# Cross-attention and two transformer layers: one instruction block for both, one matmul group fewer in the hidden projection, terms in PSUM, new instruction orders

**Profiler page.** One profiled execution on the slowest core, in us unless ns is written; L12 is line 12 of the kernel. 1 busy time (PEld: TensorE's weight loads), 2 busy tenths in 40 slices (PEclk: granted clock), 3 DMA queues, 4 the chain that ended last, 5 costly groups with the idle time before them and its releaser, 6 DMA issues.

```text
span 824.7 us, 19698 instructions
## 1 busy us (share of the span) xinstructions
PE 768.1 (93%) x7120; PEld 669.2 (81%) x7120; DVE 626.0 (76%) x1735; ACT 572.6 (69%) x1401; POOL 538.3 (65%) x698
## 2 busy tenths in 40 slices
PE   4999999983798999999999999997999999999987
PEld 4777887762566889898998978896989889898877
DVE  5888888871687887878788787879787878868732
ACT  4467777763376777786877868795968777686934
POOL 4235555654575776767667786868786776868634
PEclk9899999998799999999999999999999999999999
DMA  4043352211000001000000302020201010010111
GB/s 142 13 100 103 91 154 102 61 48 39 0 1 27 1 26 41 14 28 14 27 14 27 116 1 66 14 96 15 72 1 52 2 52 27 27 54 1 40 39 39
DMA packets 44881, 36.81 MB, mean 45 GB/s; under 512 B 10301, under 2 KB 42737, under 8 KB 44785
## 3 DMA queue, kind: packets, MB, share of 16 engines
q1 hardware_dynamic: 42880, 31.80, 13.1%
q10 hardware_dynamic: 1904, 3.76, 1.3%
HBM read 22.96 MB, written 8.39 MB: 38 GB/s over the span
## 4 chain that ended last, share of the span: by engine, by line
PE 60%; DVE 5%; ACT 3%; POOL 3%; issue 2%; DMA 1%; SPq 1%; POOLq 0%; DVEq 0%; ACTq 0%
PE l_ps L1165 15%; PE l_ps L1089 14%; PE l_ps L1176 7%; PE l_ps L1148 6%; PE l_ps L1136 5%; PE l_ps L1114 5%; PE l_ps L1123 4%; PE l_ps L1101 4%; PE l_ps L1070 1%; ACT l_probs L1226 1%; DVE l_probs L1361 1%; POOL r_w1lo L192 1%; DMA r_yn<-y 1%; DVE l_ssq L1323 1%; DVE l_rot L1331 1%
## 5 line engine op out<-in xcount | busy, mean ns | idle before, releaser
L1286 POOL TENSOR_TENSOR l_probs<-l_probs,l_share 128x128 f32<-128x128 f32 (+1 forms) x256 | 124.5, 517 | 82.5 <-DVE l_share L1366 82.5
L1226 ACT ACTIVATE l_probs<-l_probs,l_nm 128x128 f32<-128x128 f32 (+1 forms) x256 | 113.5, 445 | 23.2 <-DVE l_nm L1361 22.9
L1271 POOL TENSOR_TENSOR l_rnorm<-l_ssq,l_mhalf 128x8 f32<-128x8 f32 x64 | 104.4, 1638 | 37.3 <-DVE l_ssq L1341 37.0
L1361 DVE CUSTOM_DVE_ANT_0 l_probs<-l_ps,r_mask,l_rnorm 128x128 f32<-128x128 f32 (+1 forms) x256 | 92.8, 409 | 6.1 <-PE l_ps L1114 4.0
L1301 POOL TENSOR_TENSOR l_ulo<-l_uf,l_uhi 128x256 fp32r<-128x256 f32 x96 | 71.3, 744 | 26.0 <-ACT l_uhi L1252 25.8
L803 DVE TENSOR_REDUCE x_nm<-x_ps 128x2 f32<-128x512 f32 x128 | 79.9, 683 | 10.8 <-PE x_ps L538 9.3
L1165 PE MATMUL l_ps<-l_zThi,r_w1hi 128*128 128x256 f32 x384 | 84.0, 300 | 4.4 <-issue 4.3
L1232 ACT ACTIVATE l_probsT<-l_ps 128x384 f32<-128x384 f32 x128 | 58.3, 485 | 41.3 <-PE l_ps L1123 41.3
L1165 PE MATMUL l_ps<-l_zTlo,r_w1hi 128*128 128x256 f32 x384 | 77.1, 283 | 0.0
L1165 PE MATMUL l_ps<-l_zThi,r_w1lo 128*128 128x256 f32 x384 | 76.9, 281 | 0.0
L654 ACT ACTIVATE x_probs<-x_ps 128x512 f32<-128x512 f32 x128 | 66.1, 607 | 6.8 <-PE x_ps L565 5.7
(11 more groups left out here) (163 smaller groups left out, 2399.0 us busy)
## 6 DMA issues: line engine op xcount, KB each, us to landing
r_yn<-y SPq DMA_DIRECT2D x16, 256.0 KB, 2.7
x_xin<-in_x SPq DMA_DIRECT2D x8, 256.0 KB, 2.8
x_cin<-in_ctx SPq DMA_DIRECT2D x8, 256.0 KB, 3.1
x_xres<-in_x SPq DMA_DIRECT2D x8, 256.0 KB, 4.6
x<-x_x SPq DMA_DIRECT2D x8, 256.0 KB, 5.5
y<-x_y SPq DMA_DIRECT2D x8, 256.0 KB, 2.1
l_h<-l_y SPq DMA_DIRECT2D x16, 128.0 KB, 2.7
y<-l_h SPq DMA_DIRECT2D x8, 256.0 KB, 2.1
```

The lines of the kernel that those rows point to most:

```text
L1226: last = act.activation(probs[:, g, at], probs[:, g, at], ACT.Exp, scale=-1.0, bias=nm[:, b, g, t:t + 1], accum_out=total[:, b, g, t:t + 1])
L1271: pool.tensor_tensor(rnorm[:, b, t, c], ssq[:, b, t, c], mhalf[:, :], ALU.pow).then_inc(norm_ready.sem, 1)
L1286: last = pool.tensor_tensor(p, p, share[:, b, g, t:t + 1].to_broadcast([P, (t + 1) * P]), ALU.mult)
L1361: last = dve.tensor_tensor_reduce(probs[:, g, at], bank("scores", j, g)[:, at], mask[:, at], rnorm[:, b, t, 1, g:g + 1], BIGGEST, ALU.add, ...
```

**Timings so far.**

| | us |
|---|---|
| median of 3 runs | 827.42 (827.36 to 829.26) |
| profiled execution | 826.51 |
| its span | 824.7 |
| busy: TensorE matmul | 768.1 (93%) |
| busy: TensorE weight load | 669.2 (81%) |
| busy: VectorE | 626.0 (76%) |
| busy: ScalarE | 572.6 (69%) |
| busy: GpSimd | 538.3 (65%) |
| mean granted TensorE clock | 0.981 |

**Task.**

```python
x = x + xattn(layernorm(x), ctx, ctx, wq, bq, wk, bk, wv, bv)     # 16 heads of 16
x = x + ffn(layernorm(x), ...)                                    # 2 layers

def _layer(x, wqkv, qs, ksc, wo, lg, lb, w1, b1, w2, b2):         # 8 heads of 64
    h = shift_token(x)
    q, k, v = split(h @ wqkv, 3)
    q = l2norm(q) * qs
    k = l2norm(k) * ksc
    q, k = rotary_xpos(q, k)
    o = local_attention(q, k, v)                                  # windows of 128
    x = x + o @ wo
    h = shift_token(x)
    h = (h - mu) / sqrt(var + 1e-05) * lg + lb
    h = h @ w1 + b1                                               # w1: 256 x 2*682
    a, g = split(h, 2)
    h = a * gelu(g)
    return x + h @ w2 + b2
```

**Patch.**

- Both phases are steps in one block. Each engine's list is that of the cross-attention followed by that of the layers, with a few entries of one pulled into the other (SEAM). The banks are given out over the merged list, so a layer's stage waits only for the reader of the content that its own bank held.
- The tiles of the layers are allocated at addresses from the end of the kept tiles on, over those of the cross-attention. A stage of job 0 waits for named last uses (`freed`).
- Constants and memsets move to the beginning or into the list.
- w1 is laid out anew: the 42 last columns of part a and of part g are put into one block of 128 columns (g from column 64 on), by four transfers instead of one, so the last group of hidden needs one part of six matmuls. Gelu and product read g from partitions 64 to 105.
- The key's first rotary term is written in place in the projection's bank, and the scaled h in the bank of the turned h; both banks are released later.
- The lists of the layers are new on all engines. Those of the cross-attention are the same.

Core of the diff (re-indented lines are left out):

```diff
+WHOLE = (J - 1) * P
+HALF = P // 2
+LAST = slice(HALF, HALF + HID_LAST)
...
-    w1 = weights("w1", [P, KD, 2 * HID + P - HID_LAST])
+    w1 = weights("w1", [P, KD, 2 * WHOLE + P])
...
+    elif piece == "w1":
+        source, landing = io["w1"][l].rearrange("(k p) n -> p k n", p=P), kept.w1[2]
+        for c in range(2):
+            engine.dma_start(landing[:, :, c * WHOLE:(c + 1) * WHOLE],
+                             source[:, :, c * HID:c * HID + WHOLE]).then_inc(kept.weights_in["w1"].sem, 16)
+            engine.dma_start(landing[:, :, 2 * WHOLE + c * HALF:2 * WHOLE + c * HALF + HID_LAST],
+                             source[:, :, c * HID + WHOLE:(c + 1) * HID]).then_inc(kept.weights_in["w1"].sem, 16)
...
+LAYER = {
+    "PE": [("scores", 3, 2), ("scores", 3, 3), ("hidden", 1, 4), ("hidden", 1, 5), ("down", 1, 0), ("turn_y", 4, 0),
+        ("turn_probs", 3, 0), ("down", 1, 1), ("turn_probs", 3, 1), ("turn_probs", 3, 2), ("down", 1, 2),
+        ("turn_probs", 3, 3), ("project", 4, 0), ("project", 4, 1), ("down", 1, 3), ("project", 4, 2), ("down", 1, 4),
+        ("turn_probs", 3, 4), ("turn_h", 2, 0), ("project", 4, 3), ("down", 1, 5), ("project", 4, 4), ("values", 3, 0),
+        ("values", 3, 1), ("turn_probs", 3, 5), ("turn_probs", 3, 6), ("project", 4, 5), ("hidden", 2, 0), ("hidden", 2, 1),
+        ("turn_probs", 3, 7), ("hidden", 2, 2), ("values", 3, 2), ("values", 3, 3), ("turn_qk", 4, 0), ("turn_qk", 4, 1),
+        ("turn_qk", 4, 2), ("turn_qk", 4, 3), ("hidden", 2, 3), ("scores", 4, 0), ("output", 3, 0), ("output", 3, 1),
+        ("scores", 4, 1)],
...
+SEAM = {'PE': (193, 1, 5, 1), 'ACT': (100, 1), 'DVE': (150, 1, 2, 2), 'POOL': (44, 1, 2, 1)}
...
+def merged(engine):
+    of = [[(0,) + item for item in (samples(engine) if engine in CROSS else [])], [(1,) + item for item in jobs(engine)]]
+    listed = []
+    for i, n in enumerate(SEAM.get(engine, ())):
+        listed += of[i % 2][:n]
+        del of[i % 2][:n]
+    return listed + of[0] + of[1]
...
+    freed = {
+        "queries": [full("queries", last, 1), q_low.of(last, 1), lo_ctx.of(last, 0)],
+        "values": [full("values", last, 0)],
+        "scores": [full("scores", last, XH - 1)],
+        "sums": [full("turn_out", last, 1)],
+        "all": [att_ready.of(last, T - 1), norm_ready[1].of(last, 0)] + [out[b].of(last - 1 + b) for out in (x1_out, y_out) for b in range(2)],
+    }
...
-            "project": lambda j, g: (v_ready.of(j, g // 3) if g % 3 == 2 else terms_ready.of(j, 2 * (g // 3) + g % 3)),
+        "project": lambda j, g: (k_sum.of(j, g // 3), terms_ready.of(j, 2 * (g // 3) + 1), v_ready.of(j, g // 3))[g % 3],
...
-            "output": lambda j, g: y1_ready.of(j, 0), "turn_h": lambda j, g: z_ready.of(j, 0),
+        "output": lambda j, g: y1_ready.of(j, 0), "turn_h": lambda j, g: z_lo.of(j, 0),
...
                 if stage == "hidden":
...
-                    for a in range(2):
+                for a in range(2 if g < J - 1 else 1):
                         for e, (w, x) in enumerate(products):
                             for d in range(KD):
-                                c = a * HID + g * P
+                            c = a * WHOLE + g * P if g < J - 1 else 2 * WHOLE
...
                 if stage == "rotate":
-                    first = rot[:, 4 * b + g].rearrange("p (h d) -> p h d", d=HD)
+                first = rot[:, 4 * b + g].rearrange("p (h d) -> p h d", d=HD) if c == 1 else src
...
                 if stage == "add_k":
-                    dve.tensor_tensor(rot[:, m], rot[:, m], rot[:, 8], ALU.add).then_inc(k_sum.sem, 1)
+                dve.tensor_tensor(rot[:, m], bank("project", j, 3 * g)[:, :], rot[:, 8], ALU.add).then_inc(k_sum.sem, 1)
...
                 if stage == "high_z":
-                    act.activation(zT[0][:, b], z[:, :, :], ACT.Copy).then_inc(z_hi.sem, 1)
+                act.activation(zT[0][:, b], scaled(j), ACT.Copy).then_inc(z_hi.sem, 1)
...
-        cross_attention(nc, io, dram, kept)
-        layers(nc, io, dram, out, kept)
+        banks = Banks([ctx.enter_context(nc.psum_tensor(f"ps{i}", [P, 512], F32)) for i in range(8)])
+        cross, freed = cross_attention(nc, io, dram, kept, banks, ctx)
+        layer = layers(nc, io, dram, out, kept, banks, freed, ctx)
+        def both(name, engine):
+            steps = cross[name](engine), layer[name](engine)
+            for phase, stage, n, g in merged(name):
+                steps[phase](stage, n, g)
+        block = ctx.enter_context(nc.Block())
```

More of the change, by code:

```diff
@@ L24 @@
+import math
 from collections import namedtuple
@@ new lines, in jobs @@
+def jobs(engine):
+    first = [("clear", 0, 0)] if engine == "POOL" else []
+    return first + [(stage, k + ahead, g) for k in range(-4, JOBS + 4) for stage, ahead, g in LAYER[engine] if 0 <= k + ahead < JOBS]
+def merged(engine):
[5 more added lines that the diff above has]
+    return listed + of[0] + of[1]
@@ new lines, with cross_units @@
+CROSS_RINGS = {"other": (0, 1, 2, 3, 4, 5, 6), "scores": (0, 1, 2, 3, 4, 5, 6), "sums": (7,)}
+PER_MAX = 2
+def cross_units(stage, s, g):
+    if stage in ("keys", "queries", "values", "turn_x", "turn_max", "turn_out"):
+        return [("other", (stage, s, g))]
+    if stage == "max":
+        return [("other", (stage, s, h)) for h in range(PER_MAX * g, PER_MAX * (g + 1))]
+    if stage == "scores":
+        return [("scores", (stage, s, h)) for h in range(4 * g, 4 * g + 4)]
+    return [("sums", (stage, s, g // 2))] if stage == "sum" and g % 2 == 0 else []
@@ new lines, with layer_units @@
+LAYER_RINGS = dict.fromkeys(("turn_y", "project", "turn_qk", "scores", "turn_probs", "output", "turn_h", "hidden"), (0, 1, 2, 3, 4, 5)) | {"values": (6,), "down": (7,)}
+def layer_units(stage, j, g):
+    if stage in ("turn_y", "project", "turn_qk", "turn_probs", "turn_h", "hidden"):
+        return [(stage, (stage, j, g))]
+    if stage == "scores":
+        return [(stage, (stage, j, 2 * g)), (stage, (stage, j, 2 * g + 1))]
+    if stage == "values" and g % 2 == 0:
+        return [(stage, (stage, j, g // 2))]
+    return [(stage, (stage, j, 0))] if stage in ("output", "down") and g == 0 else []
@@ L264, in did, with cross_attention @@
+def cross_attention(nc, io, dram, kept, banks, ctx):
+    GROUPS = XH // 4
     def did(order, stage):
@@ L270, in heads @@
         return [(s, h) for s, g in did(order, stage) for h in range(count * g, count * (g + 1))]
[L272 to L293, removed]
@@ new lines, in sb, with sem, count @@
+    def sb(name, shape, dt):
+        return ctx.enter_context(nc.sbuf_tensor("x_" + name, shape, dt))
+    def sem(name):
+        return ctx.enter_context(nc.semaphore("x_" + name))
+    def count(name, keys, by=1):
+        return Count(sem(name), keys, by)
+    ident, ident_in = kept.ident, kept.ident_in
+    wslot = [sb("wslot" + s, [P, 2, KD, XH, 2, XD], F32R) for s in ("hi", "lo")]
+    xin = sb("xin", [P, 2, T, D], F32)
+    xn = sb("xn", [P, 2, T, D], F32)
+    cin = sb("cin", [P, 2, KD, N], F32)
@@ new lines, in cross_attention @@
+    qlow = sb("qlow", [P, GROUPS, N], F32R)
+    lo = sb("lo", [P, 2, 2, KD, N], F32R)
+    hi = sb("hi", [P, 2, 2, KD, N], F32R)
+    wv = [sb("wv" + s, [P, KD, D], F32R) for s in ("hi", "lo")]
+    khi = sb("khi", [P, 2, GROUPS, N], F32R)
+    klo = sb("klo", [P, 2, GROUPS, N], F32R)
+    qs = sb("qs", [P, 2, GROUPS, N], F32R)
+    sel = sb("sel", [P, XH, P], BF16)
+    mrow = sb("mrow", [P, 2, N], BF16)
+    mlow = sb("mlow", [P, N], BF16)
+    va = sb("va", [P, 2, T, XH, VW], F32)
+    oT = sb("oT", [P, 2, 4, N], F32)
@@ new lines, in cross_attention @@
+    oT_ready = count("oT_ready", did("ACT", "copy_out"))
+    rden_ready, att_ready = count("rden_ready", did("DVE", "divide")), count("att_ready", did("DVE", "divide"))
+    x1_ready = count("x1_ready", did("POOL", "residual"))
+    banks.readers[0] = {
+        "turn_x": lambda s, g: lo_x.of(s, 0), "turn_max": lambda s, g: mrow_ready.of(s, 0),
+        "keys": lambda s, g: k_low.of(s, g), "queries": lambda s, g: q_low.of(s, g), "values": lambda s, g: v_ready.of(s, 0),
+        "max": lambda s, h: max_ready.of(s, h), "scores": lambda s, h: probs_ready.of(s, h),
+        "sum": lambda s, i: oT_ready.of(s, i), "turn_out": lambda s, t: att_ready.of(s, t),
+    }
@@ new lines, in bank, with full, fills, wait_for @@
+    def bank(*unit):
+        return banks.tile(0, unit)
+    def full(*unit):
+        return filled[banks.units[0, unit][0]].of(*unit)
+    def fills(*unit):
+        return filled[banks.units[0, unit][0]].sem
+    def wait_for(engine, signal):
+        if signal[1] > 0:
+            engine.wait_ge(*signal)
+    def wait_emptied(pe, *unit):
+        banks.wait_emptied(pe, 0, unit)
+    def ctx_split(s):
+        return (lo_ctx_first, 1) if s == 0 else lo_ctx.of(s, 0)
+    last = B - 1
+    freed = {
[4 more added lines that the diff above has]
```

(195 more changed lines are left out.)

1871 lines of the change are left out of this document (831 added, 1040 removed).

**After the run.** Change in run time: -3.1%.

| | us |
|---|---|
| before, median of 4 runs beside the changed kernel | 827.39 (824.69 to 829.26) |
| after, median of 4 runs | 800.97 (799.96 to 804.34) |
| ratio | 0.969, 95% interval 0.965 to 0.973 |
| profiled execution after, span | 799.7 |
| busy after: TensorE matmul / weight load | 754.5 / 657.5 |

The span fell by 824.7 - 799.7 = 25.0 us: TensorE's busy time fell by 13.6 (768.1 to 754.5) and its idle time by 11.4 (56.6 to 45.2).

The account below looks back on a forecast made before the run. TensorE was taken to set the end nearly everywhere in the layers. From 827.4 us, 12.5 for the seam, 3 for the clock and 12 for fewer matmuls were subtracted: 800 us, between 787 and 811 in 8 cases of 10.

Parts of the forecast that it names:

- What bounds the kernel: In the layers: TensorE sets the end nearly everywhere, busy for 281.71 of 285 us from 265 to 550 us.
- The boundary: Between cross-attention and layers: in one block the first projections can begin at about 195.6 instead of 208.08, some 12.5 us.
- the clock: Stretch after the empty one: 8.01 us of busy time at granted 0.61 becomes about 5 at full, up to 3 us more.
- the wait behind the projections: TensorE's wait for the rotation after the first projections: stays, with the same chain as before.
- The hidden group: Last hidden group of each job: six matmuls instead of twelve, half of 1.52 us, times 16 jobs, 12 us.
- The lists and the terms in PSUM: In the layers: give little (a few us at the change of layers or in the last 35) and cost a little.
- the forecast's strongest case for the other side: Banks held longer and new lists make TensorE wait some 2 us in each of 16 jobs, 32 us: 832 us.

**Why the time came out as forecast, and which terms of the sum did not hold.**

**The cause.** TensorE sets the end, and the kernel went from 827.4 to 801.0 us first of all because TensorE no longer stands idle between the cross-attention and the layers: by the traces that is 12.3 us. With the barrier and the old boundary put back into the changed kernel it took 816.1 us, 15.2 more, with a hole of 9.1 us on TensorE. The six matmuls fewer in the last hidden group are the second part: computed in full again, the kernel took 808.2 us. The third part is the new lists with the terms in PSUM, which together shorten the change of layers: with old lists and terms in SBUF the kernel took 810.9 us, and four jobs over that change took 154.8 instead of 146.7 us.

**What bounds the kernel: right.** TensorE is busy for 264.8 of 265 us in the middle of the layers, and each change in its work or its holes that was undone alone appears in the time.

**The boundary, forecast at 12.5 us plus up to 3 for the clock: place and mechanism right, but the wait behind the projections was taken as unchanged.** The forecast had the first projection follow the cross-attention's sums, gave back what the low clock cost the projections, and let the wait for the rotation keep the chain it had. The first two came, and more. Counted from the last transposed maxima the first projection starts 13.9 us sooner (at 195.82 instead of 208.08 us), and the projections themselves, less the turned output that now stands among them, took 8.7 us instead of 10.7, at full clock. The third did not hold: the wait is 6.8 us instead of 3.9, since GpSimd now does the last norm of the cross-attention, 3.1 us, ahead of the key's scaling, the sums and two powers of 1.6 us each. From the last transposed maxima to the first turn of q and k it takes 29.4 us instead of 41.7, 12.3 less, so the two terms together were about 3 us too large. The low clock on the turn of q and k (0.66 from 205 to 215 us) is no new loss: its 16 transposes took 3.43 us, and before 15 of them took 3.61. With the boundary undone the same stretch took 43.0 us, 13.7 more, in a profile in which the clock was low for 10 us ahead of the hole; the medians differ by 15.2. What the forecast did not see is that only half of the gain needs the barrier gone. One block without the pulled entries took 808.7 us, because a memset of the padding stood behind the last norm on GpSimd.

**The hidden group, forecast at 12 us: over-sized.** The term halved the 1.52 us of one group of twelve and multiplied by 16. The first matmuls of a group take longer than those that follow in the stream (a pair 0.33 us, then 0.24), and that start remains. Directly, the six matmuls cost 0.70 us, a job 0.65 us, which would make 10.4 us in 16 jobs. The run with twelve measured 7.2 us in the medians and 8.3 between the profiles, counted from the first turn of q and k to the end: not every job lies on a full TensorE. The four jobs over the change of layers gave 1.7 us (148.4 against 146.7), not 2.6.

**The lists and the terms in PSUM, taken as giving and costing little: wrong, and hidden by the sum.** With the terms in PSUM and the old lists the kernel took 832.7 us, 31.7 more than changed. The key's bank is then emptied by the sum of its two terms, and the turned probabilities that follow in the ring wait 1.4 us in each of 16 jobs, 22.9 in all. This is just the mechanism of the forecast's strongest case for the other side (2 us in each of 16 jobs, 832 us); the new lists avert it, which could not be read from a busy share of 98.8%. Lists and terms together then gave 9.9 us, where the sum had nothing and the text "a few us" at the change of layers or near the end. It was the change of layers; the last 35 us have no less idle time than before (10.9 us against 8.9).

**How the sum fitted: errors that cancel, by luck.** 12.5 + 3 + 12 = 27.5 us was forecast and 26.4 came. One profile of each kernel, counted from the last transposed maxima to the end, gives 26.7, in these pieces: the boundary 12.3 (forecast 15.5); the hidden group 8.3 (forecast 12); the four jobs over the change of layers, from 473.20 to 629.08 us before (155.9) and 148.4 in the run with all twelve matmuls, 7.5 (forecast nothing); and about 1.5 us the other way in the rest, mostly behind the last turn of y, whose cause no run tells. So the boundary and the hidden group were priced 7 us too high together, and what the sum had left out made up 6 of them (7.5 - 1.5). The three undone parts give 15.2 + 7.2 + 9.9 = 32.3 us in the medians, more than the whole. Most of that excess goes when each run is held against the kernel before on its own chip: the ratios rise by 0.0156 + 0.0069 + 0.0109 = 0.0334, and the whole gain is 0.031, 27.6 against 25.6 us. The intervals are 1.2 to 3.3 us to either side, so the 2 us that remain show nothing. How the third part divides between lists and terms is not settled: new lists with the terms in SBUF took 807.7 us, in runs that spread from 803.8 to 810.1, and their four jobs 150.9 us. Nor were the moved constants and the transfers of w1 in four pieces run alone.

**What to carry to other kernels.**

Where one engine is full nearly everywhere, price the holes and the work removed from landmarks in the timeline, but check changes that lengthen the hold of a buffer against the order of its ring: a full engine tells nothing of how near its next buffer is to being late, and here the same edit cost 22 us under one order and nothing in the steady jobs under another. The joined block paid half by itself here; the other half came from moving the few entries (a memset, a transpose, its copies) that stand behind the old phase's tail on each engine. What stays of the old phase on a slower engine then stands in the new phase's first chain: here a norm of 3.1 us. The price of a shorter group of matmuls is that of its last ones, not its mean. And where a sum comes out, check its terms one by one: here three misses of 3, 4 and 6 us cancelled to 1.

**What the runs showed of the hardware.**

VectorE's operations with two operands in SBUF were at times held up for microseconds beside GpSimd, and the same operations with one operand in PSUM were not. The groups of two of them (the low half of the scaled h, the key's sum), 265 to 765 us: line, operation, count, busy, mean ns, idle before. Before:

```profile
L1402 DVE TENSOR_TENSOR l_zTlo<-l_z,l_zThi 128x512 fp32r<-128x512 f32 x14 | 30.0, 2144 | 7.9 <-ACT l_zThi L1240 7.9
L1345 DVE TENSOR_TENSOR l_rot<-l_rot 128x512 f32<-128x512 f32 x28 | 28.1, 1005 | 0.0
```

The changed kernel:

```profile
L1483 DVE TENSOR_TENSOR l_zTlo<-ps,l_zThi 128x512 fp32r<-128x512 f32 x14 | 9.5, 681 | 0.3 <-ACT l_zThi L1307 0.3
...
L1420 DVE TENSOR_TENSOR l_rot<-ps,l_rot 128x512 f32<-128x512 f32 x26 | 17.7, 680 | 0.0
```

New lists with the terms in SBUF:

```profile
L1481 DVE TENSOR_TENSOR l_zTlo<-l_z,l_zThi 128x512 fp32r<-128x512 f32 x15 | 14.3, 951 | 0.4 <-ACT l_zThi L1308 0.4
```

With an operand in PSUM the 512 columns took 0.68 to 0.69 us each time. With both in SBUF the means mislead, for they are made by a few long ones: the low half of the scaled h took 1.03 to 7.88 us before (median 1.88), 0.70 to 5.92 with old lists in the changed kernel (median 1.38), and with the new lists fourteen times about 0.68 and once 4.80. The longest of each kernel falls into GpSimd's 6 us for the low half of w1, shown above for two kernels. Before, it began at 562.97 us, and GpSimd worked on SBUF without a gap from 562.11 to 570.29; VectorE did not come in between GpSimd's instructions and was done at 570.85. In the changed kernel the form with one operand in PSUM took 0.68 us in the midst of those 6 us, and the next operation with both in SBUF, a maximum over 8 columns, took 3.57. So the operand in PSUM lets that operation through, and the hold-up falls on the next one that lacks it. The Trainium skill, "SBUF — State Buffer", section "SBUF: two separate sides", says that VectorE and GpSimd share a pair of ports that one of them holds for a whole instruction, and that a VectorE operation with two SBUF inputs needs it while GpSimd reads SBUF. These rows agree. VectorE is not the bound here, so its steady jobs did not get shorter (35.39 against 35.37 us).

Second, after a hole of 6 to 9 us the granted clock stood near 0.6 to 0.7 (0.61 before and with two blocks, the level of 1.2 GHz in part of the stretch), and pairs of 512 columns took 1.05 us instead of 0.62. A hole of that size is not its only occasion: with two blocks, and with the new lists and terms in SBUF, the clock was 0.66 from 185 to 195 us, ahead of the hole, and in the kernel before and the changed one 1.00. What a hole costs is therefore also what follows it: in the changed kernel the hole of 6.8 us is followed by short transposes, where 16 of them took 3.43 us against 1.96 in a steady job (at 339.92 us), instead of by the projections.
